# Fourth chunk turned before a key slice and copied before a high part, and max item 3 issued before a gather of keys

### What is the reference?

```python
x = x + attn_a(layernorm(x))      # this one
x = x + ffn(layernorm(x))
x = x + attn_b(layernorm(x))
x = x + ffn(layernorm(x))

# attn_a
q = rope(to_heads(x @ Wq + bq)); k = rope(to_heads(x @ Wk + bk))
v = to_heads(x @ Wv + bv)
scores = einsum('bhic,bhjc->bhij', q, k) / sqrt(8)
out = einsum('bhij,bhjc->bhic', softmax(scores), v)
return out @ Wp + bp
```

### What does the change do?

On TensorE the turn of chunk 3 goes from behind key slice 2 to ahead of it, and on ScalarE the copy of the turned chunk 3 goes from behind the high part of key slice 1 to ahead of it. Later, on TensorE, the gather of the second half of head 0's keys, `gather_k(0, 1)`, goes from behind max item 2 (and the values of chunk 2) to behind max item 3. No instruction is added or removed.

```diff
@@ ScalarE
             q_high_part()
             k_mid_part(0)
+            copy_turned(3)
             k_high_part(1)
-            copy_turned(3)
             q_mid_part()
             copy_v(0)
@@ TensorE
             keys(1)
             turn_chunk(2)
             values(0)
+            turn_chunk(3)
             keys(2)
-            turn_chunk(3)
             keys(3)
@@ TensorE, the loop over ORDER, after max_scores(o[1])
                     if o[1] == 2:
                         values(2)
+                    if o[1] == 3:
                         gather_k(0, 1)
-                    if o[1] == 3:
                         halo_max()
                     if o[1] == 4:
                         gather_k(1, 1)
```

### Where does the old version spend its time?

The page is one execution under the profiler, slowest core; times in us unless marked ns, Lnnn a source line. Parts: engine busy times, 40 slices in busy tenths (PEclk is TensorE's granted clock), DMA queues, the critical chain, the costliest instruction groups (busy, mean ns, idle before and its releaser), DMA issues.

```text
span 167.2 us, 3670 instructions; the slowest of 8 cores (163.8 to 167.2 us)
## 1 busy us (share of the span) xinstructions
PE 154.1 (92%) x1347; PEld 73.3 (44%) x1347; DVE 128.5 (77%) x253; ACT 117.8 (70%) x243; POOL 67.9 (41%) x141
## 2 busy tenths in 40 slices
PE   7999899986999999999999999999797999999883
PEld 2456453422333334334333333332344656578652
DVE  1889889886599897998989989998004683979764
ACT  3596775469689798897998988989957652505252
POOL 8957679571505531563376351201000002556300
PEclk9999999999699999999999999999999985799999
DMA  5991025555434532211221020000000000000001
GB/s 121 198 290 37 0 75 136 76 57 63 71 52 70 75 49 26 24 15 13 24 28 16 8 28 2 2 4 0 4 0 0 4 0 0 0 0 0 4 0 33
DMA packets 5033, 6.70 MB, mean 40 GB/s; under 512 B 1930, under 2 KB 3100, under 8 KB 5012
## 3 DMA queue, kind: packets, MB, share of 16 engines
q1 hardware_dynamic: 3448, 5.09, 14.2%
q0 software_dynamic: 1568, 1.38, 7.8%
HBM read 3.38 MB, written 0.33 MB: 22 GB/s over the span
## 4 chain that ended last, share of the span: by engine, by line
PE 67%; ACT 10%; DVE 9%; issue 4%; POOL 4%; DMA 4%; SPq 2%; DVEq 0%; POOLq 0%
PE psum L1482 18%; PE psum L1428 11%; PE psum L1465 11%; ACT probs L752 5%; DMA x<-in_x 4%; PE psum L1646 3%; PE psum L1652 3%; PE psum L1539 2%; PE psum L1235 2%; PE psum L1447 2%; PE psum L1291 2%; PE psum L1317 2%; DVE mpart L990 1%; POOL k_parts L478 1%; POOL probs L474 1%
## 5 line engine op out<-in xcount | busy, mean ns | idle before, releaser
L990 DVE TENSOR_REDUCE mpart<-psum 128x1 f32<-128x1024 f32 x64 | 76.0, 1218 | 10.3 <-PE psum L1428 10.3
L752 ACT ACTIVATE probs<-psum 128x512 f32<-128x512 f32 x128 | 69.6, 596 | 9.3 <-PE psum L1465 6.8
L1482 PE MATMUL psum<-probs,v 128*32 128x256 f32 x512 | 40.4, 394 | 1.1 <-ACT acc_sb L760 1.1
L1465 PE MATMUL psum<-qmx,kst 50*128 50x256 bf16 x256 | 25.4, 274 | 3.0 <-ACT probs L752 1.8
L1428 PE MATMUL psum<-kst,qst 50*128 50x512 bf16 x128 | 25.2, 390 | 0.3
L392 POOL DMA_DIRECT2D kst<-k_parts x42 | 24.4, 590 | 0.3 <-POOL k_parts L478 0.3
L502 POOL CAST nmax_p<-nmax 128x4 bf16<-128x4 f32 x16 | 3.2, 201 | 51.6 <-DVE nmax L997 51.6
L1428 PEld LDWEIGHTS psum<-kst,qst 50*128 50x128 bf16 x128 | 6.2, 93 | 25.5 <-issue 21.5
L1482 PEld LDWEIGHTS psum<-probs,v 128*32 128x32 f32 x512 | 10.8, 108 | 14.4 <-issue 9.9
L1465 PEld LDWEIGHTS psum<-qmx,kst 50*128 50x128 bf16 x256 | 9.7, 94 | 12.7 <-ACT probs L752 8.0
L623 ACT ACT_TABLE_LOAD x8 | 10.3, 1283 | 0.8 <-PEq L1805 0.7
(11 more groups left out here) (210 smaller groups left out, 227.0 us busy)
## 6 DMA issues: line engine op xcount, KB each, us to landing
x<-in_x SPq DMA_DIRECT2D x4, 256.0 KB, 4.7
w_late<-in_w_late SPq DMA_DIRECT2D x1, 832.0 KB, 6.2
kst<-k_parts SPq DMA_DIRECT2D x14, 48.0 KB
kst<-k_parts POOLq DMA_DIRECT2D x14, 48.0 KB, 2.7
kst<-k_parts SPq DMA_DIRECT2D x14, 32.0 KB
kst<-k_parts POOLq DMA_DIRECT2D x14, 32.0 KB, 2.7
qst<-q_scratch SPq DMA_DIRECT2D x2, 168.0 KB
qst<-q_scratch SPq DMA_DIRECT2D x2, 112.0 KB
```

What stands on the lines that cost most here:

```text
L752: act.activation(probs[:, (h // 2) % 2, h % 2, KT_ITEM * g:KT_ITEM * (g + 1), :].rearrange("p t n -> p (t n)"), bank(n % SLOTS), ACT.Exp, ...
L990: dve.tensor_reduce(mpart[:, h % 2, qt, n:n + 1], max_banks(use), AX_X, ALU.max).then_inc(max_taken, 1)
L1465: last = pe.matmul(bank((first + half) % SLOTS)[:, k * OWN:(k + 1) * OWN], kst[a:b, h, t * P:(t + 1) * P], qmx[a:b, h % 2, :], start=True, ...
L1482: last = pe.matmul(acc_strips(pair)[STRIP * s:STRIP * (s + 1), :], v32[:, t, 2 * pair + e, :], probs[:, pair % 2, e, t, :], start=(it == 0 ...
```

### What were the times without the change?

| what | before |
|---|---|
| time, median of 3 runs | 168.58 us (167.51 to 169.59) |
| the profiled execution: its own time | 169.03 us |
| its span on the slowest core (core 5) | 167.2 us |
| spans of the eight cores | 163.8 to 167.2 us |
| mean granted TensorE clock of the cores | 0.969 (core 5) to 1.000 (cores 0, 4, 6) |
| busy, core 5 | PE 92%, DVE 77%, ACT 70%, POOL 41% |
| chain that ended last, by engine | PE 67%, ACT 10%, DVE 9%, issue 4%, POOL 4%, DMA 4% |

### What was predicted before the run?

After the first 33 us PE was taken as the limit, so changes in its order would reach the end nearly whole. +0.32 and about +0.05 on 168.6 gave 169.0 us; the stated forecast was 168.9 us, range 167.6 to 170.1.

### Faster or slower?

The kernel now needs 4.2% more time.

| what | before | after |
|---|---|---|
| time, median of four runs | 169.06 us (167.51 to 169.59) | 176.30 us (175.66 to 177.84) |
| ratio | 1 | 1.042, 95% interval 1.036 to 1.048: slower |
| profiled execution: its time, span of the slowest core | 169.03 us, 167.2 us (core 5) | 176.48 us, 174.7 us (core 0) |
| cores at a mean granted clock of 1.000 | three, 163.8 to 164.1 us | five, 164.5 to 165.0 us |

A forecast was written before the change was run, and what follows sets the result against it.

The forecast's parts named there:

- key slice 2 comes later: On PE in the first 33 us: chunk 3's turn (0.60 us) goes first, so key slice 2 and its rotation come about 0.6 us later.
- the copy of chunk 3 on ACT is hidden by POOL's work: On ACT the 0.58 us copy delays slice 1's high part from 18.3 to 18.85 us; POOL takes it only at 18.97.
- the chain to the first gather of keys stays (0.0 to 0.1 us): Before the first gather of keys: the first move leaves the chain as it was and costs 0.0 to 0.1 us.
- the last rotation on DVE was to start 0.1 to 0.25 us later: On DVE: the 0.45 us wait for key slice 3 goes, so the last rotation starts only 0.1 to 0.25 us later.
- Max item 3 ahead of the gather lengthens the chain by 0.32 us: On the chain to max item 4: item 3 no longer hides under ACT's copy of the gather, adding 0.32 us.
- what DVE gains is not kept: On DVE: item 3 comes some 0.4 us sooner, but the next items wait for the same copy, so nothing is kept.
- The sum of +0.4 us: Whole kernel: +0.32 us for the second move and about +0.05 for the first, so 168.6 + 0.4 = 169.0 us.
- chance of phase: Clock of the slowest core: by chance some 2.5 us hang on it, the larger uncertainty of the forecast.
- one more fall as the way to about 172 us: Slowest core: PE's shifted idle time brings another clock fall, 2.5 us or more; slower by over 2% got 0.05.

### Why was the prediction wrong?

The main cause of the slowdown is a fall of TensorE's clock from 2.4 to 1.2 GHz on single cores, on the one that set the time from about 23.8 us on, where the change moved PE's idle time. In the profiled execution the slowest core ran at a granted clock of 0.50 until about 44 us and took 174.7 us, while five cores at full clock took 164.5 to 165.0 us. With both moves kept and the two idle times filled by six matmuls on zeros, the kernel took 0.998 of the time of before (0.994 to 1.002), in place of 1.042. In none of its ten executions did a core's mean clock lie under 0.96; with both moves and no filling, in each of four one was at 0.931 or less.

Point by point:

- **With the turn of chunk 3 ahead of it, key slice 2 comes later; the copy of chunk 3 on ACT is hidden by POOL's work; the chain to the first gather of keys stays (0.0 to 0.1 us).** The price held. From key slice 1 to the first gather of keys PE took 9.17 us on core 0 both before (13.57 to 22.74) and after (14.05 to 23.22). One detail missed, at no cost: the last rotation on DVE was to start 0.1 to 0.25 us later, but on core 5 it started 7.94 us after key slice 1 (13.57 to 21.51) in place of 8.17 (12.69 to 20.86).
- **Max item 3 ahead of the gather lengthens the chain by 0.32 us, and what DVE gains is not kept.** This held. From the first gather of keys to max item 4 it was 7.90 us before on core 0 (22.74 to 30.64) and 8.23 us after on core 5 (22.72 to 30.95), both at full clock there: 0.33 us more. On core 5 DVE took item 3 0.44 us sooner and item 4 0.33 us later, counted from the first gather.
- **The sum of +0.4 us.** By the schedule alone it was near: the cores at full clock took 0.7 us longer (median 164.6 against 163.9 us), of which 0.4 us were there when key slice 1 began (median 13.71 against 13.30 us), ahead of the change. But it is the slowest core that is timed.
- **The clock: "chance of phase", 2.5 us for one fall, and one more fall as the way to about 172 us, with a chance of 0.05 for over 2% slower.** This is the step that failed, in its chance and in its size. The prediction named the way that it went, shifted idle time and a fall of the clock, and then put next to nothing on it. It followed each engine's waits along the chain and noted that DVE's wait goes away, but not where PE would wait next. PE's 0.7 us pause ahead of the last f32 key slice was gone, and 0.36 + 0.25 us came up at 21.8 to 23.2 us, among short matmuls. In all four executions the kernel took 175.66 us or more. From the first gather of keys to the first scores, core 0 took 22.11 us in place of the 13.47 us of a core at full clock: 8.6 us of the 10.1 us that it was behind, where 2.5 us had been put. Of the rest, 0.5 us was there at the first gather of keys, and the clock fell a second time at 142 to 154 us (0.89 and 0.83). That the idle time cost nothing on the chain was right; what it cost came through the clock.

The two moves share the loss. With the turn and its copy moved alone, the kernel took 1.020 of the time of before (1.011 to 1.028), and the slowest core was at half clock from about 25 to 32 us. With the gather moved alone it took 1.003 (0.998 to 1.009), and four cores fell after 30 us instead. Together they cost 1.042. How the loss divides is not settled, since each core falls or not by itself and the kept runs are few.

Why the clock of core 0 stayed down for 20 us is open as well. The gather's move made the wait ahead of max item 4 longer (0.67 us in place of 0.35 on cores at full clock; the 0.95 us on core 0 hold one of two matmuls whose record is missing, as the first one's weights were loaded 0.54 us into it). But that wait comes at about 35.4 us, and up to 33 us PE's order was the one of the run with the turn alone, in which the clock came back after some 7 us. With the later wait filled and the early one left, a core fell at about 24.6 us and was back at 31.4 us, ahead of the added matmuls (32.65 us). So no run shows that the second wait holds down a clock that the first let fall.

Two other readings were tried. The unbroken f32 work from 13 to 21 us is not the cause: filling the early idle time left even less of a break, and no core fell before 32 us. Nor is the order of turn and key slice as such: it was kept in that run, and in the kernel before, with 1.03 us of idle time put ahead of the gather of queries by three more additions on VectorE and nothing moved, three cores fell at about 25 us and the profiled execution took 174.03 us. Whether the short matmuls beside the new waits matter, or only where the waits lie, no run separates.

On the mechanism, the Trainium skill, page "TensorE: Matmul & The Clock Gate", section "Part 1: The HAM clock gate", says that a monitor sets the array's clock by how busy PE has lately been, at one of two rates, and that "the default state is throttled, and activity releases the throttle". The trace agrees on the two rates, 1.00 and 0.50 in the windows, and matmuls on zeros held it at 1.00. It also shows that busy records alone don't tell when the throttle is released: core 0 stayed at 0.50 from 24 to 32 us with PE busy for all 8 us. The same section says that the window over which the monitor looks runs free and doesn't start anew with a kernel. The runs are in line with that, and don't show it by themselves: all eight cores of the changed kernel have the same two waits, 0.35 to 0.36 and 0.23 to 0.25 us, and one of them fell behind these waits, at 23.8 us.

### What carries over to other kernels?

When an order is changed, follow the idle time of TensorE as well as the chain: list where its waits were and where they will be, also those that cost nothing on the chain, and read the granted clock behind them. With eight cores and the slowest one timed, a fall that each core shows only now and then is paid in most runs: one of eight cores fell early here, and all four executions were slower. So read the clock and span of every core, and try a few matmuls on zeros in the gap, ahead of the wait, before judging the order itself; here that took 1.042 back to 0.998.

### What was not expected of the hardware?

- On one of eight cores, waits of 0.36 and 0.25 us, with short matmuls around them, were followed by a fall of the clock that lasted some 20 us, though PE was busy 19.55 of the 20.5 us from 23.5 to 44 us. Busy time at half clock looks like full use: the busy share, 92%, was the same before and after.
- At half clock the f32 products of the values took 2.08 us in place of 1.16, the gather of keys 1.48 in place of 0.83, and the halo scores 1.93 in place of 1.06; ACT's copy of the gather stayed at 0.69 us.
- With six matmuls of 128 x 512 on zeros more, 0.2 to 0.3 us each, all eight cores of the profiled execution stayed at 1.00 from 20 to 44 us.
